# Residual loads on GpSimd's queue, a new order of the sigmoid and softplus rounds, and the last state made in bf16

## The edit

The order of the rounds becomes a table. In block 0 the sigmoid rounds come first and the softplus rounds last; in block 1 it is the other way round, so that neighbouring blocks meet with the same function. The nine tiles are handed out by a table that rotates from group to group, and ScalarE waits for the last reader of each tile by another. VectorE's combination is written once for each block and iteration in the new order. The last state is written directly as bf16, without writing XI and copying it. XI is loaded by GpSimd's queue, and the activation on it stands after the fifth round of its own block. GpSimd's output work is woven between these loads.

```diff
+    ROUNDS = {(0, 0): ((0, 2), (1, 2), (2, 2), (0, 1), (1, 1), (2, 1)),
+              (0, 1): ((0, 1), (1, 1), (2, 1), (0, 2), (1, 2), (2, 2)),
+              (1, 0): ((0, 2), (0, 0), (1, 2), (1, 0), (2, 2), (2, 0), (0, 1), (1, 1), (2, 1)),
+              (1, 1): ((0, 1), (1, 1), (2, 1), (0, 2), (0, 0), (1, 2), (1, 0), (2, 2), (2, 0))}
...
+        def evac(g, it, b, k):
+            back, lit, lb, op = LAST[it, b][k]
+            if g >= back:
+                a.wait_ge(sem["v_k"], kop(g - back, lit, lb, op))
+            dst = slot(g, it, b, k)
             for hf in range(2):
-                n = 2 * r + hf
+                n = 2 * rnd(g, it, b, k) + hf
                 a.wait_ge(sem["t_c"], n + 1)
...
         def part_b(g, b):
...
-                if b == 0 and k == 3:
+                if b == 0 and k == 2:
                     halt(g, 0)
-                    residual_in(g, 1)
+                if k == 4:
+                    residual_in(g, b)
...
-                if g + 1 < NG and b == 1 and k == 5:
-                    residual_in(g + 1, 0)
...
-        def second(g, b):
...
-            v.scalar_tensor_tensor(XI[b], M, ph1[:, b:b + 1], XI[b], ALU.mult, ALU.add).then_inc(sem["v_k"], 1)
-            v.drain()
-            v.tensor_copy(IB[b], XI[b]).then_inc(sem["v_cb"], 1)
+        def last_state(g, b, M):
...
+            v.scalar_tensor_tensor(IB[b], M, ph1[:, b:b + 1], XI[b], ALU.mult, ALU.add).then_inc(sem["v_k"], 1)
+            v.drain().then_inc(sem["v_cb"], 1)
+
+        def second_0(g):
+            T7, T8 = TS[7], TS[8]
+            c1, c2 = cw1[g % 2][:, 0:1], cw2[g % 2][:, 0:1]
+            g0, a0, g1, a1, g2, a2, s0, s1, s2 = [slot(g, 1, 0, k) for k in range(9)]
+            ready(g, 1, 0, 1)
+            v.scalar_tensor_tensor(a0, g0, sw_ap, a0, ALU.mult, ALU.mult).then_inc(sem["v_k"], 1)
+            ready(g, 1, 0, 3)
+            v.scalar_tensor_tensor(a1, g1, c1, a1, ALU.mult, ALU.mult).then_inc(sem["v_k"], 1)
...
+            ready(g, 1, 0, 8)
+            v.scalar_tensor_tensor(s2, g2, c2, s2, ALU.mult, ALU.mult).then_inc(sem["v_k"], 1)
+            v.drain()
+            v.tensor_tensor(T8, T8, s2, ALU.add).then_inc(sem["v_k"], 1)
+            v.drain()
+            v.tensor_tensor(T8, T8, T7, ALU.mult).then_inc(sem["v_k"], 1)
+            v.drain()
+            v.tensor_tensor(a0, a0, T8, ALU.subtract).then_inc(sem["v_k"], 1)
+            last_state(g, 0, a0)
...
     def ffn_gpsimd(q):
-        for B in range(2 * NG):
-            if B > 0:
-                q.wait_ge(sem["v_f"], B)
+        def load_residual(g, b):
+            B = 2 * g + b
+            if g > 0:
+                q.wait_ge(sem["v_cb"], 6 * (g - 1) + 5 + b)
+            q.dma_start(out=XI[b], in_=s_x2[B * 128:(B + 1) * 128, :]).then_inc(sem["d_XI%d" % b], 16)
...
+        for g in range(NG):
+            if g >= 2:
+                norm(2 * (g - 2) + 1)
+                give(2 * (g - 2) + 1)
+            if g + 1 < NG:
+                load_residual(g + 1, 0)
+            if g >= 1:
+                norm(2 * (g - 1))
+            if g + 1 < NG:
+                load_residual(g + 1, 1)
+            if g >= 1:
+                give(2 * (g - 1))
...
     def ffn_sync(e):
...
-            for b in range(2):
-                while g >= 1 and done < 48 * (g - 1) + 24 + 8 * b + RING:
-                    load_piece(done)
-                    done += 1
-                if g + 1 < NG:
-                    e.wait_ge(sem["v_cb"], 6 * g + 5 + b)
-                    load_residual(g + 1, b)
+            while g >= 1 and done < 48 * (g - 1) + 32 + RING:
+                load_piece(done)
+                done += 1
```

More of the change, by code:

```diff
@@ L933, in kop, with slot @@
         return 54 * g + (12 * b if it == 0 else 24 + 15 * b) + i + 1
+    ROUNDS = {(0, 0): ((0, 2), (1, 2), (2, 2), (0, 1), (1, 1), (2, 1)),
[3 rows of a table added]
+    PLACE = {(0, 0): (6, 0, 1, 3, 4, 2),
[3 rows of a table added]
+    NEXT = (2, 5, 6, 3, 4, 0, 1)
+    LAST = {(0, 0): ((1, 1, 1, 4), (1, 1, 1, 5), (1, 1, 1, 6), (1, 1, 1, 8), (1, 1, 1, 9), (1, 1, 1, 10)),
[5 rows of a table added]
+    def slot(g, it, b, k):
+        p = PLACE[it, b][k]
+        for _ in range(g):
+            p = NEXT[p]
+        return TS[p]
     def ffn_tensor(t):
@@ L1040, in part_b @@
                     t.wait_ge(sem["v_hm"], 12 * g + 6)
-                control(rnd(g, 0, b, k), 0, k % 3, b, 1 + k // 3)
+                src, page = ROUNDS[0, b][k]
+                control(rnd(g, 0, b, k), 0, src, b, page)
                 if g >= 2 and 6 * b + k < 8:
@@ L1049, in part_d @@
                     t.wait_ge(sem["a_g"], tile_no[g, "C", 2] + 1)
-                if b == 0 and k == 1:
+                if b == 0 and k == 2:
                     t.wait_ge(sem["v_hm"], 12 * g + 12)
[L1052 to L1055, removed]
+                src, page = ROUNDS[1, b][k]
+                control(rnd(g, 1, b, k), 1, src, b, page)
                 if g >= 1 and b == 0 and k >= 2:
@@ L1193, in residual_in @@
                 .then_inc(sem["a_xi"], 1)
-        def evac(r, slot, func):
+        def evac(g, it, b, k):
[3 more added lines that the diff above has]
+            dst = slot(g, it, b, k)
             for hf in range(2):
-                n = 2 * r + hf
+                n = 2 * rnd(g, it, b, k) + hf
                 a.wait_ge(sem["t_c"], n + 1)
-                a.activation(out=TS[slot][:, hf * 512:(hf + 1) * 512], in_=bank(n % 4), func=func) \
-                    .then_inc(sem["a_c"], 1)
+                a.activation(out=dst[:, hf * 512:(hf + 1) * 512], in_=bank(n % 4),
+                             func=AF.Softplus if ROUNDS[it, b][k][1] == 1 else AF.Sigmoid).then_inc(sem["a_c"], 1)
@@ L1202, in part_b @@
         def part_b(g, b):
-            sg0 = 3 if b == 0 else 6
             for k in range(6):
[L1206 to L1212, removed]
-                if b == 0 and k == 3:
+                evac(g, 0, b, k)
@@ L1214, in part_b @@
+                if b == 0 and k == 2:
                     halt(g, 0)
-                    residual_in(g, 1)
+                if k == 4:
+                    residual_in(g, b)
         def part_d(g, b):
-            sa0, sa1 = (4, 6) if b == 0 else (6, 4)
             for k in range(9):
[L1220 to L1230, removed]
+                evac(g, 1, b, k)
@@ L1231, in part_d @@
+                if b == 0 and k == 4:
                     halt(g, 1)
@@ L1233, in part_d @@
                     route_mask(g + 1, k - 1)
-                if g + 1 < NG and b == 0 and k == 3:
+                if g + 1 < NG and b == 0 and k == 5:
                     route_weight(g + 1)
-                if g + 1 < NG and b == 1 and k == 5:
-                    residual_in(g + 1, 0)
         def finish(B):
@@ L1252, in ffn_scalar @@
             route_mask(0, i)
-        residual_in(0, 0)
         for g in range(NG):
@@ L1373, in finish, with ready, state_out @@
             v.bn_aggr(fmv, fst).then_inc(sem["v_fs"], 1)
[L1375 to L1378, removed]
-            v.wait_ge(sem["a_xi"], 2 * g + b + 1)
[L1380 to L1383, removed]
-            v.drain()
[L1385 to L1398, removed]
+        def ready(g, it, b, k):
+            v.wait_ge(sem["a_c"], 2 * rnd(g, it, b, k) + 2)
+        def state_out(g, b):
+            T7, T8 = TS[7], TS[8]
+            U = slot(g, 0, b, 3 * b)
+            v.wait_ge(sem["a_xi"], 2 * g + b + 1)
+            v.tensor_tensor(T7, XI[b], mubc, ALU.subtract).then_inc(sem["v_k"], 1)
             if b == 0:
@@ L1403, in first @@
             v.drain()
-            v.scalar_tensor_tensor(U, U, nh1[:, b:b + 1], T[7], ALU.mult, ALU.mult).then_inc(sem["v_k"], 1)
+            v.scalar_tensor_tensor(U, U, nh1[:, b:b + 1], T7, ALU.mult, ALU.mult).then_inc(sem["v_k"], 1)
             v.drain()
             v.tensor_tensor(XI[b], XI[b], U, ALU.add).then_inc(sem["v_k"], 1)
-            v.scalar_tensor_tensor(V1[b], T[8], nh[:, b:b + 1], T[7], ALU.mult, ALU.mult).then_inc(sem["v_k"], 1)
+            v.scalar_tensor_tensor(V1[b], T8, nh[:, b:b + 1], T7, ALU.mult, ALU.mult).then_inc(sem["v_k"], 1)
             if g > 0:
@@ L1413, in first, with first_0 @@
             v.tensor_copy(VB[b], V1[b]).then_inc(sem["v_cb"], 1)
-        def second(g, b):
[L1416 to L1426, removed]
+        def first_0(g):
+            T8 = TS[8]
+            c1, c2 = cw1[g % 2][:, 0:1], cw2[g % 2][:, 0:1]
+            g0, g1, g2, s0, s1, s2 = [slot(g, 0, 0, k) for k in range(6)]
+            ready(g, 0, 0, 3)
+            v.scalar_tensor_tensor(g0, g0, sw_ap, s0, ALU.mult, ALU.mult).then_inc(sem["v_k"], 1)
+            v.tensor_scalar(T8, s0, sw_ap, None, ALU.mult).then_inc(sem["v_k"], 1)
+            ready(g, 0, 0, 4)
+            v.scalar_tensor_tensor(g1, g1, c1, s1, ALU.mult, ALU.mult).then_inc(sem["v_k"], 1)
@@ L1427, in second @@
             v.drain()
-            v.tensor_tensor(T[8], T[8], T[1], ALU.add).then_inc(sem["v_k"], 1)
-            v.wait_ge(sem["a_c"], 2 * r + 14)
```

(134 more changed lines are left out.)

## The computation

```python
def _inl(ctrl, xs, vs, mu):
    a, b, g = jnp.split(ctrl, 3, axis=-1)
    v_next = jax.nn.sigmoid(a) * vs - jax.nn.softplus(b) * (xs - mu)
    x_next = xs + DT * jax.nn.sigmoid(g) * v_next
    return (x_next, v_next)
...
v = jnp.zeros_like(xf)
integrated = xf
for _ in range(ITERS):                      # ITERS = 2
    ctx = jnp.concatenate([integrated, v], axis=-1)
    shared_ctrl = _gelu(ctx @ shared_w1 + shared_b1) @ shared_w2 + shared_b2
    x_sh, v_sh = _inl(shared_ctrl, integrated, v, mu)
    ...                                     # the same for K = 2 routed experts, weighted: x_r, v_r
    x_next = sw * x_sh + (1.0 - sw) * x_r
    v_next = sw * v_sh + (1.0 - sw) * v_r
    halt = jax.nn.sigmoid(_gelu(integrated @ halt_w1 + halt_b1) @ halt_w2 + halt_b2)
    integrated = integrated + halt * (x_next - integrated)
    v = v + halt * (v_next - v)
refined = _gelu(integrated @ refine_w1 + refine_b1) @ refine_w2 + refine_b2
out = xf + integration_weight * refined
```

## The kernel as it stood

| what | value |
|---|---|
| time, median of 3 executions | 2541.25 us (lowest 2540.18) |
| the profiled execution's own time | 2534.93 us |
| its span, slowest core | 2533.4 us |
| mean granted TensorE clock, by core | 0.943 to 0.949 of full speed |
| TensorE busy, 1800 to 1900 us | 91.69 us of 100 |
| VectorE busy, 1800 to 1900 us | 72.27 us of 100 |
| ScalarE busy, 1800 to 1900 us | 59.47 us of 100 |
| activation table loads of the rounds | 64 of 1283 ns |
| ScalarE idle before the residual activation, all groups | 69.4 us |
| VectorE idle before the first operation on a gate of the second iteration | 91.2 us in 8 waits |

### Its profile

One profiled execution on the slowest core, in us unless ns is written; L12 is line 12 of the kernel. 1 busy time (PEld: TensorE's weight loads), 2 busy tenths in 40 slices (PEclk: granted clock), 3 DMA queues, 4 the chain that ended last, 5 costly groups with the idle time before them and its releaser, 6 DMA issues. The chain is left out here.

```text
span 2533.4 us, 37329 instructions; the slowest of 8 cores (2518.6 to 2533.4 us)
## 1 busy us (share of the span) xinstructions
PE 2185.5 (86%) x11344; PEld 1032.8 (41%) x11344; DVE 1044.5 (41%) x1445; ACT 1656.0 (65%) x2170; POOL 245.8 (10%) x316
## 2 busy tenths in 40 slices
PE   5999992799999999999999895779898898989875
PEld 3433440333333333333333343444546363645433
DVE  5433552010001000000000284596777869695871
ACT  1344221799999999999999645455565656555541
POOL 1200003110000000000000040000111111011112
PEclk9999996899999999999999997899899998989897
DMA  9953417932222232221110183022535443453546
GB/s 179 158 121 96 137 54 119 140 61 55 56 55 55 55 58 54 36 35 30 30 30 9 60 259 107 9 84 84 175 100 164 147 148 134 125 188 104 171 154 200
DMA packets 239902, 255.75 MB, mean 101 GB/s; under 512 B 145425, under 2 KB 159761, under 8 KB 237666
## 3 DMA queue, kind: packets, MB, share of 16 engines
q1 hardware_dynamic: 191522, 216.15, 31.3%
q0 software_dynamic: 48192, 37.21, 9.1%
HBM read 227.14 MB, written 50.59 MB: 110 GB/s over the span
## 5 line engine op out<-in xcount | busy, mean ns | idle before, releaser
L706 ACT ACTIVATE Ab<-pf 128x1024 bf16<-128x1024 f32 x1024 | 943.2, 1195 | 58.2 <-PE pf L679 57.2
L679 PE MATMUL pf<-Ab,Vb 128*65 128x512 bf16 x2048 | 610.7, 379 | 68.8 <-ACT Ab L706 36.7
L665 PE MATMUL pf<-QTa,KTa 65*128 65x512 bf16 x2048 | 609.4, 378 | 28.4 <-DMA QTa<-C 27.6
L679 PEld LDWEIGHTS pf<-Ab,Vb 128*65 128x65 bf16 x2048 | 223.1, 110 | 309.5 <-issue 86.7
L1199 ACT ACTIVATE T<-pf 128x512 f32<-128x512 f32 x480 | 259.8, 603 | 99.0 <-PE pf L1032 35.7
L723 DVE COPY Osb<-pf 65x1024 f32<-65x1024 f32 x32 | 39.1, 1220 | 660.4 <-PE pf L679 660.4
L665 PEld LDWEIGHTS pf<-QTa,KTa 65*128 65x128 bf16 x2048 | 146.5, 96 | 352.9 <-issue 313.8
L394 PE MATMUL pf<-XnT,wT 128*128 128x512 bf16 x768 | 181.7, 383 | 2.0 <-DVE wT L444 1.1
L1095 PE MATMUL pf<-ring,hrT 128*128 128x512 bf16 x512 | 142.3, 408 | 43.0 <-DMA ring<-s_fw 42.7
L1027 PE MATMUL pf<-CW,HL 128*128 128x512 bf16 x480 | 146.3, 417 | 21.7 <-ACT T L1199 21.0
L526 ACT ACTIVATE sqt<-Kst 128x512 bf16<-128x512 bf16 x64 | 40.3, 630 | 172.3 <-DVE Kst L469 172.0
(11 more groups left out here) (223 smaller groups left out, 2535.3 us busy)
## 6 DMA issues: line engine op xcount, KB each, us to landing
ring<-s_fw SPq DMA_DIRECT2D x384, 256.0 KB, 4.4
xt<-xb SPq DMA_DIRECT2D x32, 512.0 KB, 9.9
s_v<-Vst SPq DMA_DIRECT2D x8, 1040.0 KB, 5.9
Vb<-s_v SPq DMA_DIRECT2D x16, 520.0 KB, 10.5
s_kt<-Kst SPq DMA_DIRECT2D x8, 1024.0 KB, 4.2
KTa<-s_kt SPq DMA_DIRECT2D x16, 512.0 KB, 6.9
rb<-s_rc SPq DMA_DIRECT2D x32, 256.0 KB, 4.7
f2f<-fw SPq DMA_DIRECT2D x16, 512.0 KB, 8.8
```

The lines of the kernel that those rows point to most:

```text
L665: mm = t.matmul(bank(2 * (m % 3) + hf), KTa[bi][0:65, kt * 128:(kt + 1) * 128], QTa[bi][0:65, q0:q0 + 512], start=True, stop=True)
L679: mm = t.matmul(bank(6 + hf)[0:65, :], Vbv[:, kt, :], Abuf[m % 3][:, hf * 512:(hf + 1) * 512], start=kt == 0, stop=kt == 31)
L706: a.activation(out=Abuf[m % 3], in_=bank(2 * (m % 3), 2), func=AF.Exp, scale=0.125) \
```

## Expected

VectorE was taken to set the pace where the change acts; 1.4 + 0.9 + 0.6 = 2.9 us a group, 23 us over eight, plus some 3 us in the first groups, gave 2515 us, range 2496 to 2536.

## Measured

The edit cost 0.52% of the run time.

The kernel became slightly slower: the ratio to the kernel before is 1.0052, 95% interval 1.0033 to 1.0072. The kernel after took 2555.48 us and the kernel before 2541.0 us beside it. In some executions of each kernel the cores of one die or of both show a lower granted clock and run some per cent longer, and every time and ratio here leaves these out: of the kernel after three of six remain, with 2550.14, 2555.48 and 2557.33 us, while the median over the five timed ones was 2620.58 us.

What follows compares the result with a forecast made beforehand.

Steps and rivals of the forecast that it cites:

- Two bf16 copies, 1.4 us a group, and VectorE's 0.9 us wait go: On VectorE's chain in each group: two copies of 0.69 us and a 0.90 us wait were to disappear.
- that the cost only moves: GpSimd's addition, which stretched a VectorE operation from 1.23 to 3.33 us, moves past the second block; nothing counted.
- Block 0 of the second iteration: VectorE's tail after the ninth round was to end near 1873.3 instead of 1874.6: 1.3 us, 0.7 already counted as copy.
- TensorE reaches the end of the ninth round when it did before: Block 0, second iteration: the ninth round's end was kept at 1865.07 as before, its eviction put near 1866.5.
- the first step of the prediction: Where the change acts, VectorE was said to set the pace, running almost without a gap, with 0.90 us of waiting.
- Some 3 us more are saved in the first groups: First groups, where no refinement products share the rounds: some 3 us more saved over the kernel.
- TensorE's waits for the ring and the table loads are worth little: TensorE's 6.93 us ring wait and ScalarE's three 1.28 us loads a group were said to lie mostly beside VectorE's chain.
- The slower way that was named: GpSimd waits for the second block, delaying the last residual and stretching two operations by 2.1 us each: about 2 us net a group.

## Afterwards

### Why the prediction was wrong

The prediction was 2515 us (2496 to 2536), a gain of 1%; the kernel took 2555.48 us, a loss of 0.5%. The main cause of the outcome is the new order of the rounds, above all in block 0 of the second iteration. Without the new order, with only the residual loads on GpSimd's queue and the bf16 state, the kernel took 2526.6 us, 0.9963 of before; with it, 1.0052 of before. In the traces the order lengthens the stretch from the last velocity of the first iteration to the last state of block 0 from 51.4 us to 56.1 in the mean of groups 1 to 6. Against the 51.5 us of the kernel before that is 4.6 us, and 2.4 of them are there at full clock; the other 2.2 or so go with half clock on TensorE.

- *Two bf16 copies, 1.4 us a group, and VectorE's 0.9 us wait go.* The size was about right and the account incomplete. From the last state of block 0 to that of block 1 the stretch fell by 2.4 us, 27.3 to 24.9, with this part alone: a copy of 0.69 us and GpSimd's addition, which had stretched a 1.23 us VectorE operation to 3.33. The addition then lands on the next block, where a scaling that takes 0.75 us by itself took 2.85; that the cost only moves was predicted. Behind the last state the way to the next velocity grew from 16.3 to 17.2 us. Together with its smaller waits this part made a group 1.7 us shorter (114.7 to 113.0 from velocity to velocity) where 2.3 were predicted.
- *Block 0 of the second iteration: five operations of VectorE behind the ninth round, so the block ends 1.3 us earlier, copy included.* This step failed, in two ways. First, I looked only at what follows the ninth round. After the sixth round was ready VectorE had twelve operations to do, 15.3 us, and the last three rounds came faster than it could take them (at full clock the ninth lay ready for 2.3 us): it was the sixth round that set the end. At full clock the stretch to the start of the last state was 53.5 us in the new order and 51.1 before, 2.4 us longer, where the step had it 0.6 shorter (1.3 less the copy, which comes behind that start). Moving one of the twelve, the subtraction of mu that had run in idle time before, took away 1.1 us; filling a wait of TensorE, the one of the next point, with refinement products took away 0.6; with both, 51.7 were left. No run separates the 0.6 us that remain.
- *TensorE reaches the end of the ninth round when it did before.* The second way, and the larger one on the slowest core. I took the pace of TensorE from the old order. In the new one two short shared rounds fill the four banks while ScalarE loads its table, and TensorE waits 1.44 us. Counted from the last velocity, the ninth round ended after 43.7 us before and 45.0 in the new order, both at full clock. In 15 of 48 middle stretches the granted clock then was 0.50 for 10.2 us, with matmuls that take 1.03 us a four at full clock taking 1.89; there the round ended after 49.8 us and the stretch was 58.4 us long. With the refinement products moved one round forward the wait was gone, no stretch had such a fall, and the kernel took 2538.6 us, 15 to 17 us less. Moving the subtraction alone left the wait in place but gave 2539.0, 11 to 16 us less, with 4 such falls in 48. A fall costs time here because VectorE waits for the rounds in this stretch; the first step of the prediction, that VectorE sets the pace wherever the change acts, does not hold in it. In the second block, where it does hold, up to 10.2 us at half clock left the 24.8 us as they were. What decides whether a fall follows the wait is left open.
- *Some 3 us more are saved in the first groups.* The other way round. With sigmoid first VectorE can do nothing until the fourth round of the first block is evicted; it waited 9.70 us there, and from the first eviction to the first velocity took 23.3 us instead of 18.0. With the old order and the rest of the change it took 17.2.
- *TensorE's waits for the ring and the table loads are worth little.* Nothing speaks against it, and no run took them away alone. The waits for the ring fell from 42.7 to 2.6 us and 24 table loads went, and the order that removed the loads lost time.
- *The slower way that was named, a late last residual and two more operations stretched by GpSimd's addition, 2556 us.* It was not it: that part alone made the kernel faster, 0.9963 of before. That its 2556 us lies beside the measured time is luck.

In all six traces the granted clock is 0.50 or 1.00 wherever it is recorded, 1.2 or 2.4 GHz, and one and the same wait was followed by a fall in 23 cases and by none in 25. The Trainium skill, page "TensorE: Matmul & The Clock Gate", Part 1, says that the array's clock passes at one of two levels, 1.2 or 2.4 GHz, by how busy the engine has been, and that the monitor runs freely and does not start with the kernel. The two levels agree with this case; that the same wait has different outcomes fits a free-running monitor, but no run shows that it is the reason.

A VectorE addition of 1.23 us took 3.33 us when it began 0.10 us into a GpSimd addition of 2.35 us (before), and a scaling of 0.75 us took 2.85 us when it began 0.14 us into one of 2.43 us (after). The Trainium skill, page "SBUF — State Buffer", section "SBUF: two separate sides", says of the port pair that VectorE and GpSimd share that it is an exclusive lock and that the loser blocks. Both cases agree with it: VectorE's operation ended 1.1 and 0.6 us behind GpSimd's.

### What to carry to other kernels

When rounds are reordered, write down for the engine that sets the pace how much work is still to do after each arrival, and not only after the last; the largest sum of arrival and remaining work sets the end. Count also what an operation's old place was worth: one that stood in idle time costs its full length once it is moved into the run. And look at what short pieces in front do to the producer: if they fill its buffers while the consumer is still preparing, put other work of the producer in that gap, since a wait of little more than a microsecond can be followed by ten at half clock.

### What the runs showed of the hardware

In the kernel after, a TensorE wait of 1.44 us (up to 1.8 on two cores) came once in each of 48 stretches. Within 0.5 us of its end the granted clock went from 1.00 to 0.50 in 23 of them, for 10.2 us in 15 and for 3.4 us in 8, while matmuls ran back to back; behind the other 25 waits it stayed at 1.00. With work in place of the wait there was no fall at this place. The falls can come group after group: the slowest core had four groups of 119.5 us in a row, each with its 10.2 us at half clock, and with one operation of 1.1 us moved on VectorE no core had two in a row. Half clock cost time here only where another engine waited for TensorE: 3.4 to 10.2 us of it in the second block left that block's 24.8 us unchanged.
